# Text layers of an early-fusion embedding on Trainium2: scores in row groups of 64, attention output in pairs of samples, its projection in float32, no variance operations on VectorE

**Trace summary.** The page is one execution under the profiler, slowest core; times in us unless marked ns, Lnnn a source line. Parts: engine busy times, 40 slices in busy tenths (PEclk is TensorE's granted clock), DMA queues, the critical chain, the costliest instruction groups (busy, mean ns, idle before and its releaser), DMA issues. The chain is left out here.

```text
span 2338.2 us, 59088 instructions
## 1 busy us (share of the span) xinstructions
PE 2116.1 (91%) x20401; PEld 1735.9 (74%) x20401; DVE 1734.7 (74%) x5336; ACT 1418.7 (61%) x3034; POOL 1144.8 (49%) x1520
## 2 busy tenths in 40 slices
PE   6999999955999999999999995399999996999998
PEld 6999999955888888888888885266666664666665
DVE  4655555435788888888888886558888874888888
ACT  2222222211788888888888886446666655666663
POOL 4333333212677777777777775523333324443441
PEclk8999999975999999999999997569999996999999
DMA  3000003000000000000000000000000000000000
GB/s 92 15 14 13 13 13 81 12 1 0 2 3 3 2 3 2 3 2 2 2 3 2 3 2 1 1 1 2 2 1 2 2 2 2 10 9 9 9 9 11
DMA packets 38897, 21.16 MB, mean 9 GB/s; under 512 B 28696, under 2 KB 38040, under 8 KB 38554
## 3 DMA queue, kind: packets, MB, share of 16 engines
q1 hardware_dynamic: 38654, 17.97, 3.1%
HBM read 14.60 MB, written 3.36 MB: 8 GB/s over the span
## 5 line engine op out<-in xcount | busy, mean ns | idle before, releaser
L452 PE MATMUL im_c<-im_a_hi,im_w 128*128 128x256 f32 (+2 forms) x1920 | 427.3, 317 | 14.2 <-POOL im_a_lo L362 14.2
L452 PEld LDWEIGHTS im_c<-im_a_hi,im_w 128*128 128x128 f32 x1920 | 320.6, 190 | 31.3 <-POOL im_a_lo L362 14.4
L452 PE MATMUL im_c<-im_a_lo,im_w 128*128 128x256 f32 (+2 forms) x960 | 302.9, 315 | 0.0
L1099 POOL TENSOR_TENSOR tx_KB<-tx_KF,tx_head_rows 128x1248 fp32r<-128x1248 f32 x128 | 290.2, 2267 | 23.2 <-PE tx_scores_t L1442 15.2
L356 POOL TENSOR_TENSOR im_rstd<-im_var_eps,im_power 128x4 f32<-128x4 f32 x64 | 68.7, 1073 | 282.7 <-DVE im_var_eps L291 282.7
L917 DVE TENSOR_REDUCE tx_mpad<-tx_scores 77x8 fp32r<-77x616 f32 x256 | 202.1, 789 | 2.7 <-PE tx_maxT L1430 1.9
L285 DVE BATCH_NORM_STATS2 im_stats<-im_h 128x6 f32<-128x128 f32 (+1 forms) x192 | 47.6, 302 | 190.1 <-ACT im_h L397 110.8
L452 PEld LDWEIGHTS im_c<-im_a_lo,im_w 128*128 128x128 f32 x960 | 182.3, 190 | 8.3
L1261 ACT ACTIVATE tx_PT<-tx_scores_t 77x624 f32<-77x624 f32 x256 | 176.0, 688 | 16.9 <-PE tx_scores_t L1442 4.6
L1442 PE MATMUL tx_scores_t<-tx_QP,tx_KB 128*77 128x78 f32 x2048 | 183.9, 240 | 0.0
L1442 PEld LDWEIGHTS tx_scores_t<-tx_QP,tx_KB 128*77 128x77 f32 x2048 | 172.4, 150 | 9.1 <-issue 0.3
(11 more groups left out here) (321 smaller groups left out, 6107.9 us busy)
## 6 DMA issues: line engine op xcount, KB each, us to landing
im_x<-x SPq DMA_DIRECT2D x16, 384.0 KB, 3.4
out<-h SPq DMA_DIRECT2D x32, 64.0 KB
tx_toks<-x_txt SPq DMA_DIRECT2D x1, 1925.0 KB
im_raw<-L_tok_conv_w SPq DMA_DIRECT2D x1, 1280.0 KB, 8.6
out<-h SPq DMA_DIRECT2D x32, 38.5 KB
im_raw<-L_tok_conv_w SPq DMA_DIRECT2D x1, 960.0 KB, 4.6
im_raw<-L_tok_conv_w SPq DMA_DIRECT2D x1, 640.0 KB, 5.8
tx_raw_W<-L_txt_W SPq DMA_DIRECT2D x2, 256.0 KB, 6.6
```

Source lines behind the costliest of these rows:

```text
L452: last = pe.matmul(acc[:, :, d0:d1], w[c][:, slot, part], img[:, b0_:b1_, d0 + shift:d1 + shift, kj:kj + J], start=opens, stop=closes)
L1099: pool.tensor_tensor(KB[:, q % 2, t], KF[:, t].bitcast(F32).unsqueeze(1).broadcast_to([P, HPT, QW]), head_rows[:].unsqueeze(2).broadcast_t ...
```

**Starting point.**

| what | value |
|---|---|
| median of 3 runs | 2316.54 us |
| span of the profiled execution | 2338.2 us |
| PE busy | 2116.1 us (91%) |
| DVE busy | 1734.7 us (74%) |
| ACT busy | 1418.7 us (61%) |
| POOL busy | 1144.8 us (49%) |
| instructions | 59088 |

**Task.**

```python
for i in range(4):
    q = heads(x @ Wq[i] + bq[i])                 # (64, 8, 77, 8)
    k = heads(x @ Wv[i] + bv[i])
    v = heads(x @ Wv[i] + bv[i])
    attn = softmax(q @ k.T / sqrt(8))
    y = join_heads(attn @ v) @ Wo[i] + bo[i]
    x = x + layer_norm(y, ln1_g[i], ln1_b[i])
    h = gelu(x @ W1[i] + b1[i])                  # 256 wide
    y = h @ W2[i] + b2[i]
    x = x + layer_norm(y, ln2_g[i], ln2_b[i])
return layer_norm(x, fin_g, fin_b)
```

**Patch.** Heads 2j and 2j + 1 now lie in group j of the two tensors (before: heads 4t + j). A scores matmul covers one half of the rows (two groups, 64 rows) of one tensor, and `KB` has two masked copies, not four; the two halves write to different banks. The weighing adds the two tensors' heads into one output of 25 rows for each group (V has 16 zero columns between its two heads), so that the output of a sample is one tile of 128 rows, and two samples share one copy, two transposes and one division. The output is no longer split into high and low parts: `turn_o` transposes float32 rows, and `project_o` is one float32 matmul a sample over 65 rows, the last of which carries the bias. The split of the layer's middle rows (`hi_f`) moves from ScalarE to GpSimd. The squares get a 65th column of 64 times epsilon and the gains are scaled by 8 in the setup, so that the sum of squares goes to the power directly, without `tensor_scalar`; GpSimd's two waits before the row sums (`let_sum_a`, `let_sum_y`) are gone.

```diff
-        KB = sb("KB", [P, 2, TENSORS, HPT, QW], F32R)
+        KB = sb("KB", [P, 2, TENSORS, 2, QW], F32R)
...
-                def var_a(q):
+                def sum_squares_a(q):
                     if live(q):
                         dve.wait_ge(a_squared, q + 1)
-                        dve.tensor_reduce(a_sums[:, q % 2], a_square[:, q % 2], AX.X, ALU.add).then_inc(a_summed, 1)
-                        dve.wait_ge(a_summed, q + 1)
                         if q >= 2:
                             dve.wait_ge(a_power, q - 1)
-                        dve.tensor_scalar(a_var_eps[:, q % 2], a_sums[:, q % 2], 1.0 / D, EPS, ALU.mult, ALU.add)\
-                            .then_inc(a_var, 1)
+                        dve.tensor_reduce(a_sums[:, q % 2], a_square[:, q % 2], AX.X, ALU.add).then_inc(a_summed, 1)
...
                 def cut_f(q):
                     if live(q):
+                        pool.wait_ge(x_mid, q + 1)
+                        if q >= 1:
+                            pool.wait_ge(f_turned, q)
+                        pool.tensor_copy(xs_f[0:R, :, 0:D], quads(q)).then_inc(f_hi, 1)
                         pool.wait_ge(f_hi, q + 1)
                         pool.tensor_tensor(xs_f[0:R, :, D:], quads(q), xs_f[0:R, :, 0:D].bitcast(F32), ALU.subtract)\
                             .then_inc(f_cut, 1)
...
-                        pool.tensor_tensor(KB[:, q % 2, t], KF[:, t].bitcast(F32).unsqueeze(1).broadcast_to([P, HPT, QW]),
-                                           head_rows[:].unsqueeze(2).broadcast_to([P, HPT, QW]), ALU.mult)\
+                        pool.tensor_tensor(KB[:, q % 2, t], KF[:, t].bitcast(F32).unsqueeze(1).broadcast_to([P, 2, QW]),
+                                           half_rows[:].unsqueeze(2).broadcast_to([P, 2, QW]), ALU.mult)\
                             .then_inc(k_split[t], 1)
...
                     power_a(n - 4)
-                    cut_o(n - 3)
                     power_y(n - 5)
-                    let_sum_y(n - 5)
-                    let_sum_a(n - 4)
...
-                def copy_outs(q, b):
-                    if live(q):
-                        act.wait_ge(weighed, q * QUAD + b + 1)
+                def copy_outs(q, pair):
+                    if live(q):
+                        act.wait_ge(weighed, q * QUAD + 2 * pair + 2)
                         act.activation(oU[:], outT, ACT.Copy).then_inc(out_copied, 1)
...
                         for t in range(TENSORS):
-                            k = KB[:, q % 2, t].rearrange("p j (b s) -> p j b s", b=QUAD)[:, :, b]
-                            last = pe.matmul(scores[0:R, t, 0:HPT * SP_TXT], QF[:, q % 2, t, b, 0:R], k, start=True, stop=True)
+                            for g in range(PAIRS):
+                                rows = slice(2 * GROUP * g, 2 * GROUP * (g + 1))
+                                k = KB[rows, q % 2, t].rearrange("p m (b s) -> p m b s", b=QUAD)[:, :, b]
+                                last = pe.matmul(scores[0:R, g, t * 2 * SP_TXT:(t + 1) * 2 * SP_TXT],
+                                                 QF[rows, q % 2, t, b, 0:R], k, start=True, stop=True)
                         last.then_inc(scored, 1)
...
                         for t in range(TENSORS):
-                            for j in range(HPT):
-                                k = KB[:, q % 2, t, j].rearrange("p (b s) -> p b s", b=QUAD)[:, b, 0:R]
-                                last = pe.matmul(scores_t[0:R, t, j * SP_TXT:(j + 1) * SP_TXT], k, QP[:, b % 2, t],
-                                                 start=True, stop=True)
+                            for m in range(2):
+                                for g in range(PAIRS):
+                                    rows, at = slice(2 * GROUP * g, 2 * GROUP * (g + 1)), (2 * t + m) * SP_TXT
+                                    k = KB[rows, q % 2, t, m].rearrange("p (b s) -> p b s", b=QUAD)[:, b, 0:R]
+                                    last = pe.matmul(scores_t[0:R, g, at:at + SP_TXT], k, QP[rows, b % 2, t],
+                                                     start=True, stop=True)
                         last.then_inc(scored_t, 1)
...
                         for t in range(TENSORS):
                             for j in range(HPT):
-                                last = pe.matmul(outT[32 * j:32 * j + DH + 1, t], V[:, q % 2, b, t * HPT + j],
-                                                 PT[:, b % 2, t, j * SP_TXT:(j + 1) * SP_TXT], start=True, stop=True)
+                                v = V[:, q % 2, b * HPT + j].rearrange("p t c -> p (t c)")[:, t * (DH + 1):t * (DH + 1) + V_COLS]
+                                at = (2 * t + j % 2) * SP_TXT
+                                last = pe.matmul(outT[GROUP * j:GROUP * j + V_COLS, b % 2], v,
+                                                 PT[:, b % 2, j // 2, at:at + SP_TXT], start=t == 0, stop=t == TENSORS - 1)
...
-                def turn_outs(q, b):
-                    if live(q):
-                        pe.wait_ge(out_copied, q * QUAD + b + 1)
-                        for t in range(TENSORS):
-                            last = pe.transpose(out_bank[0:R, 256 + t * P:256 + (t + 1) * P], oU[:, t, 0:R], ident[:])
+                def turn_outs(q, pair):
+                    if live(q):
+                        pe.wait_ge(out_copied, q * 2 + pair + 1)
+                        for k in range(2):
+                            last = pe.transpose(out_bank[0:R, 256 + k * P:256 + (k + 1) * P], oU[:, k, 0:R], ident[:])
...
-                        at, end = SEC["bo"]
-                        pe.matmul(in_rows("a"), ones[:], w_all[:, q // U, at:end].unsqueeze(1).broadcast_to([P, QUAD, D]),
-                                  start=True, stop=False)
                         for b in range(QUAD):
-                            for part in range(2):
-                                last = pe.matmul(in_rows("a")[:, b], oT[:, b, 0:R], sec(q, "o", part),
-                                                 start=False, stop=b == QUAD - 1 and part == 1)
+                            last = pe.matmul(in_rows("a")[:, b], oT[:, b, 0:R], wo_f[:, q // U], start=True, stop=True)
```

More of the change, by code:

```diff
@@ L539 @@
 _at = 0
-for _name, _width in (("q", 2 * 2 * P), ("k", 2 * 2 * P), ("v", 2 * D), ("o", 2 * D), ("bo", D),
-                      ("ff1", 2 * FF), ("b2", D)):
+for _name, _width in (("q", 2 * 2 * P), ("k", 2 * 2 * P), ("v", 2 * D), ("ff1", 2 * FF), ("b2", D)):
     SEC[_name] = (_at, _at + _width)
@@ L552 @@
 TENSORS = HEADS // HPT
+PAIRS = HPT // 2
+V_COLS = 16 + DH + 1
 def place_heads(dve, dst, src, head_dim, group, done):
@@ L560, in place_heads, with place_text_heads @@
             src.rearrange("p l (j c) -> p l j c", c=head_dim)).then_inc(done, 1)
+def place_text_heads(dve, dst, src, done):
+    for copy in range(3):
+        for t in range(TENSORS):
+            dve.tensor_copy(
+                dst.rearrange("p l (t j r) -> p l t j r", t=TENSORS, r=GROUP)[:, :, t, :, copy * DH:(copy + 1) * DH],
+                src.rearrange("p l (j t c) -> p l j t c", t=TENSORS, c=DH)[:, :, :, t]).then_inc(done, 1)
 class TextInputs:
@@ L622, in text_branch @@
     SCALE = 1.0 / float(np.sqrt(DH))
+    ROOT_D = float(np.sqrt(D))
     with ExitStack() as ctx:
@@ L670, in _ @@
                 def _(pool):
-                    pool.memset(V[:], 1.0).then_inc(cleared, 1)
+                    pool.memset(V[:], 0.0).then_inc(cleared, 1)
                     pool.memset(power[:], -0.5).then_inc(cleared, 1)
                     pool.memset(ones[:].bitcast(F32), 1.0).then_inc(cleared, 1)
-                    for t in (xT, xTf, oT, QP, mpad):
+                    pool.memset(oT[:], 1.0).then_inc(cleared, 1)
+                    for t in (xT, xTf, QP, mpad):
                         pool.memset(t[:].bitcast(F32), 0.0).then_inc(cleared, 1)
-                    pool.memset(head_rows[:], 0.0).then_inc(cleared, 1)
+                    pool.memset(half_rows[:], 0.0).then_inc(cleared, 1)
                     pool.wait_ge(cleared, 9)
+                    for k in range(2):
+                        pool.memset(V[:, k, :, :, DH:DH + 1], 1.0)
                     for j in range(HPT):
                         rows = slice(GROUP * j, GROUP * (j + 1))
-                        pool.memset(head_rows[rows, j:j + 1], 1.0).then_inc(indexed, 1)
+                        pool.memset(half_rows[rows, j % 2:j % 2 + 1], 1.0).then_inc(indexed, 1)
                         pool.wait_ge(indexed, 2 * j + 1)
@@ L710, in _ @@
                         .then_inc(ones_set, 1)
+                    for m in ("ln1_g", "ln2_g"):
+                        gains = inputs.rows_all[:, 0:LAYERS, ROWS_OF.index(m)]
+                        dve.tensor_scalar(gains, gains, ROOT_D, None, ALU.mult)
                     dve.wait_ge(inputs.w_loaded, inputs.N_W * 16)
@@ L726, in _ @@
                     dve.wait_ge(centre, 11)
-                    dve.tensor_copy(bo_hi[:], bo_row[:]).then_inc(centre, 1)
```

(74 more changed lines are left out.)

123 lines of the change are left out of this document (44 added, 79 removed).

**Effect.** Slower: a run takes 0.84% more time than it did.

| | before | changed |
|---|---|---|
| median of 18 runs each | 2315.9 us | 2338.4 us |
| lowest and highest | 2314.2 to 2319.7 us | 2315.0 to 2361.1 us |
| ratio to before, 95% interval | 1 | 1.0084 (1.0066 to 1.0102) |
| profiled execution, own time | not given | 2335.5 us |
| its span and mean granted clock | 2338.2 us, 0.938 | 2333.3 us, 0.921 |

The change makes the kernel 0.8% slower by that ratio, and its runs spread over 46 us where those of before spread over 5.5 us. The ratio is of fast runs alone and leaves out the 2361.1 us; the two medians of the table are 1.0% apart. The spread goes with the clock: of the changed kernel's 18 runs, the one with the highest mean granted clock, 0.930, is the fastest (2315.0 us), and the one with the lowest, 0.907, the slowest (2361.1 us).

The account below looks back on a forecast made before the run. PE was taken to bound the text layers' 13.3 us step; after the cuts latency sets 11.7 us, 1.6 us less over 66 steps, 106 us, minus a few for setup: 2213 us, range 2170 to 2258.

Parts of the forecast that it names:

- the step at full clock: Text layers: one step falls from 13.3 to 11.7 us, 1.6 us less, with latency deciding.
- a chain of 11.3 us: Text layers, each unit's second half: first row sum through GELU and down projection to next row sum, hardly shortened, 11.3 us.
- forecast 106 us: Text layers: 1.6 us less a step over 66 steps, of which the setup takes back a few us.
- the rival: Text layers: PE idles more, the granted clock may fall to its lower level, about 2450 us; chance of slower 0.09.
- PE bounds them: Text layers: PE, with 12.8 us of work a step against 11.8 for DVE and ACT, bounds the steps.
- The cuts on PE: Text layers, per step: output transposes 0.8 us, output projection about 0.4, scores with transposed scores 0.9; PE to about 10.7.
- the key spread on GpSimd halved: Text layers: GpSimd's spread of the keys, run twice a step, halves, 2.3 us less.
- VectorE and ScalarE were relieved: Text layers: from 11.8 us of work a step each, VectorE comes to about 10.1 and ScalarE to about 10.4.

**Why the prediction was wrong.**

**The outcome and its cause.** A gain of 103 us was forecast, with 9% for a slower kernel; the kernel became slower by 0.8%, and its median is 22.5 us longer (2338.4 against 2315.9 us). The main cause of its being slower, and not somewhat faster, is TensorE's granted clock. With the scores computed in halves of 64 rows, the clock drops to 1.2 GHz for 3.4 us in twenty steps of the text layers, at 1.49 us each (14.40 us for such a step against 12.91 us), and stays low for 119 us instead of 78.5 us at their start. With the scores put back to 128 rows, and everything else as changed, no such drop is left, and the kernel takes 2297.95 us: 0.8% less than the 2315.9 us of before, and 1.2% less by the ratio to the runs of before beside it. The other parts of the change are a gain; the row groups spoil it. They do not do so by themselves: with the halves kept and GELU replaced by a plain copy, which took away TensorE's wait of 0.33 us a step, the clock stayed at full too in the body of the layers (one run).

**The step that failed.** The larger part of the miss is not the clock but the step at full clock. The prediction put it at 11.7 us, 1.6 us shorter, by a chain of 11.3 us; it measured 12.91 us, 0.42 us shorter, so about 80 of the forecast 106 us never came. The clock took a further 41 us (29.8 us in the twenty steps, 10.9 us at the start). The two together are the miss of 125 us but for some 4 us. Even with the clock's loss gone, at 2297.95 us, the kernel lies above the range, which ended at 2258 us.

**The clock was named as the rival, but as all or nothing.** It was priced at a whole stage at the lower level, 2450 us, with a chance of 9% (by its own 16 us a step over 66 steps it would rather be some 2490 us). What came was a partial fall, repeated with every second step. The 40 slices of the profile before showed the clock low where PE starves, at the borders of stages; that a kernel whose PE is busy for 96% of the time could lose it in the middle of a stage was not considered. The Trainium skill, "TensorE: Matmul & The Clock Gate", section "HAM oscillation — how this bites in real kernels", describes a clock that falls anew in each round of a loop and puts it down to long waits of TensorE. The repetition agrees with this trace; the long waits don't, since the longest wait marked on a PE matmul in such a step is 0.33 us, and here the measurement decides.

**"PE bounds them" was read from busy time.** PE's 12.8 us of busy time a step was taken as work that a cut would shorten one for one. Its busy time also covers short gaps: in the changed kernel a matmul of the transposed scores lasts 242 ns, while eight of them start within 0.40 us, so a gap of less than some 0.2 us behind one does not show. PE stayed at 240 of 250 us after the cuts. Before, the step of 13.33 us fits a ring through GpSimd: 10.2 us of its work nearly back to back, then 3.15 us of waiting for the row sums; no run isolated this ring. Leaving GELU and its table loads out of the kernel before changed nothing (2317.3 against 2317.4 us, with PE's wait moved elsewhere), so neither ScalarE's chain nor that wait of PE set the step.

**The cuts on PE were over-sized.** By the starts of successive groups at full clock, the transposed scores went from 0.59 to 0.42 us a sample on average (0.7 us a step), the output transposes from 1.05 to 0.50 us a step, the projection from 0.81 to 0.66 us, the scores from 1.29 to 1.23 us: 1.4 us in all, where 2.1 us were forecast. About 1 us of that came back as short gaps in PE's order, such as 0.61 us instead of 0.29 us between the transposes of the middle rows and the next scores, which now wait for VectorE's maximum. The full-clock step gained 0.42 us instead of 1.6 us.

**The chain was under-sized, and it was not the one named.** The chain through the feed-forward half was put at 11.3 us. Against the measured 12.91 us, two paths are tight at once. One is PE's own order with its wait for GELU: without GELU the step was 12.54 us, shorter by little more than that wait, though 1.28 us of table load had left the chain. The other runs from the down projection over the square, the sum, the power, the normed rows and the key cut back to PE: with 1.00 us added to the power alone, the step grew by 0.97 us. So without the added microsecond this path is 12.88 us long, and a path of that length which GELU had no part in would not have let the step fall to 12.54 us. This suggests that the two share the rest of the ring, PE's stretch with its wait for GELU or ScalarE's order with the table loads, and differ only between the down projection and the next keys; the traces fit this, but no run isolated it. Adding durations along one chain showed neither path.

**What was right:** the key spread on GpSimd halved (2.27 to 1.23 us), VectorE and ScalarE were relieved (195 and 202 us of 250 us, from 222 each), and no engine but PE came near filling the step.

**What to carry to other kernels.**

A change that takes work from TensorE must be priced with its clock. Look at the granted clock in the windows view, stretch by stretch, and count short full-clock steps and long low-clock steps apart, because their mean hides both effects. TensorE's busy share does not say that it bounds a stage: compare the starts of successive groups, and try one microsecond more or less on a suspected hand-off. When a bundle of changes comes out level or slower, undo its parts one by one; here one part of four hid a gain of about 1%. Compare such variants with runs of before made beside them, and by the stretch that the change touches: the time of one execution also holds what the clock did in other stages.

**What the runs showed of the hardware.**

The clock's answer to a small gap was out of proportion here. One added wait of 0.84 us a step on TensorE, with its instructions the same, took the mean granted clock in the text layers from 0.95 to 0.73 and the kernel from 2338 to 2532 us (one run). The longer steps alone account for some 63 of these 193 us.

Which quantity the clock follows was not settled. PE's busy share was higher with 64 rows (240.8 of 250 us, clock 0.95) than with 128 rows (238.5 us, clock 1.00). The weight loads' busy time was 190.4 us with the low stretches, and 189.3 us without them when eight extra matmuls a step were run. Neither number by itself tells the two levels apart. What kept the clock at full in the body of the layers was either other work (128 rows, or eight extra matmuls a step) or one wait less (no GELU); at the start of the layers only the 128 rows did, where the low stretch was 78.5 us and not 119 us or more.

A `tensor_scalar` of 77 x 4 numbers on VectorE took 1.34 us in the kernel before without GELU, where it started at 1007.58 us and ended with GpSimd's key spread at 1008.9 us; its twin, which started at 1010.58 us, within 0.14 us of the end of a GpSimd subtraction, took 0.17 us. The row sum just before it ran beside the same key spread in its usual 0.41 us. The Trainium skill, "Advanced Engine Details and Errata", section VectorE Performance Modes, says that two-port operations of VectorE and GpSimd's instructions block each other; the trace agrees in that the one operation was held until the spread ended. That it is a two-port operation is not shown by the trace.
